# Two node blocks finished ahead of the last edge sums, and a rearranged start of the feed-forward stage

### What is the reference?

```python
x = x + gnn(layernorm(x), ...)                 # RMS norm, @W_down (256), @Wl, @Wr, 4 heads
  msg = xl[src] + xr[dst]                      # 20000 edges and 1250 self-loops
  act = jnp.where(msg > 0, msg, 0.2 * msg)
  e = einsum('ehd,hd->eh', act, att)
  p = jnp.exp(e - segment_max(e, dst)[dst])
  alpha = p / (segment_sum(p, dst)[dst] + 1e-16)
  out = segment_sum(alpha[..., None] * xl[src], dst) @ W_up
x = x + ffn(layernorm(x)[None], ...)[0]
  h = silu(fp4(x) @ fp4(w_gate).T) * (fp4(x) @ fp4(w_up).T)    # 352 wide
  out = fp4(h) @ fp4(w_down).T
```

### What was edited?

- VectorE takes the score sums of blocks 0 and 1 once 79 of the 83 pairs are summed, and works out their shares and joins block 0 while TensorE sums the last four pairs; blocks 2 to 9 follow after the last pair. TensorE's sum of scores of pair 79 waits for that read.
- The self-loops of blocks 2 to 9 are weighed on GpSimd, two blocks at a time, no longer on VectorE.
- Block 0 is normalised, quantised and turned in halves of 512 columns; the residual of block 1 goes between. The order of VectorE's other work in the stage is new, and PSUM banks and waits follow it.
- The block scales of the weight quantiser and their inverses lie in PSUM bank 5 and not in SBUF, so the projection of xr cycles through three banks and not four.

```diff
-XR_BANKS = (4, 5, 2, 3)
-UP_BANKS = ((5, 0), (6, 1), (5, 0), (3, 0)) + ((4, 4),) * (NB - 4)
+XR_BANKS = (4, 2, 3)
+UP_BANKS = ((6, 5), (0, 6), (1, 0), (2, 3)) + ((4, 4),) * (NB - 4)
+XQ_BANKS = ((7, 7), (1, 7)) + ((1, 2),) * (NB - 2)
...
         node_ext = sb("node_ext", [BN, NB, EXT])
         psum = ctx.enter_context(nc.psum_tensor("psum", [P, 8, 512], fp32))
         bank = [psum[:, n, :] for n in range(8)]
+        wq_scale, wq_inverse = bank[5][:, 0:NQ], bank[5][:, NQ:2 * NQ]
...
+            def weigh_self(n):
+                two = slice(2 * n, 2 * n + 2)
+                nc.gpsimd.tensor_tensor(per_head_of(xl_back[:, two, 0:HID]), per_head_of(xl_back[:, two, 0:HID]),
+                                        share_of(1, 2 * n, 2 * n + 2), ALU.mult).then_inc(self_weighed, 2)
+
+            def power(b):
                 one = slice(b, b + 1)
                 pool.wait_ge(f_var_ready, b + 1)
                 nc.gpsimd.tensor_tensor(r_y[:, one], r_a[:, one], r_half[:, one], ALU.pow).then_inc(f_power_ready, 1)
+
+            pool.wait_ge(xl_in, 32)
+            pool.wait_ge(shares_scaled, 2)
+            pool.wait_ge(self_weighed, 2)
+            weigh_self(1)
+            power(0)
+            for n in range(2, NB // 2):
+                weigh_self(n)
+            for b in range(1, NB):
+                power(b)
...
-                nc.scalar.activation(xr_sb[:, b, :], bank[XR_BANKS[b % 4]][0:BN, 0:HID], ACT.Copy,
+                nc.scalar.activation(xr_sb[:, b, :], bank[XR_BANKS[b % 3]][0:BN, 0:HID], ACT.Copy,
...
+            def share_powers(first, last):
+                act.wait_ge(shares_in, 1 if first == 0 else 2)
+                some = shares[:, :, first:last, :]
+                nc.scalar.activation(some, some, ACT.Exp).then_inc(shares_ready, 1)
+
+            def normalise_halves(b):
+                act.wait_ge(norm_in, b + 1)
+                for half in range(2):
+                    columns = slice(half * 512, half * 512 + 512)
+                    nc.scalar.activation(f_y[:, columns], x1[:, b, columns], ACT.Identity, bias=shift[:, b:b + 1],
+                                         scale=r_y[:, b:b + 1]).then_inc(normed, 1)
+
+            def below_half(half):
+                columns = slice(half * 512, half * 512 + 512)
+                act.wait_ge(x_rounding_in, half + 1)
+                nc.scalar.activation(f_w[:, columns], f_v[:, columns], ACT.Copy, scale=1.0 - 2.0 ** -24).then_inc(x_exact, 1)
...
+            share_powers(0, 2)
             attended_out(0)
+            share_powers(2, NB)
             attended_out(1)
-            normalise(0)
+            normalise_halves(0)
             attended_out(2)
-            below_x(0)
+            below_half(0)
+            below_half(1)
             attended_out(3)
-            attended_out(4)
             xqT_out(0)
             normalise(1)
...
-                most, scale = block_numbers(kind, q_max), block_numbers(kind, q_scale)
+                most, scale = block_numbers(kind, q_max), block_numbers(kind, wq_scale)
                 link(nc.vector.tensor_reduce(most, in_blocks(kind, q_in), AX.X, ALU.max, apply_absolute_value=True))
                 link(nc.vector.tensor_scalar(scale, most, 1.0 / 6.0, 1e-12, ALU.mult, ALU.max))
-                mark(nc.vector.reciprocal(most, scale))
+                mark(nc.vector.reciprocal(block_numbers(kind, wq_inverse), scale))
...
-                nc.vector.tensor_tensor(in_blocks(kind, q_v), in_blocks(kind, q_in), per_element(kind, q_max),
+                nc.vector.tensor_tensor(in_blocks(kind, q_v), in_blocks(kind, q_in), per_element(kind, wq_inverse),
...
-                                        per_element(kind, q_scale),
+                                        per_element(kind, wq_scale),
...
-
-            dve.wait_ge(step_summed, PAIRS)
-            dve.wait_ge(xl_in, 32)
...
+            dve.wait_ge(step_summed, PAIRS - 4)
+
+            def node_scores(first, last):
+
+                dve.wait_ge(step_summed, PAIRS - NB // 2 + 1 if first == 0 else PAIRS)
+                some = slice(first, last)
+                sums = bank[5][0:BN, 0:NB * EXT_AT].rearrange("p (b e) -> p b e", e=EXT_AT)
+                nc.vector.tensor_reduce(node_ext[:, some, :], sums[:, some, 0:FLAG].rearrange("p b (k e) -> p b e k", k=3), AX.X,
+                                        ALU.add).then_inc(nodes_read, 1)
+                nc.vector.tensor_scalar(node_absent[:, some, :], sums[:, some, FLAG:PARTS], -1.0, BIG, ALU.add,
+                                        ALU.mult).then_inc(nodes_read, 1)
+                dve.wait_ge(nodes_read, 2 if first == 0 else 4)
+                link(nc.vector.tensor_tensor(node_rise[:, some, :], node_ext[:, some, H:EXT],
+                                             node_absent[:, some, :].broadcast_to([BN, last - first, H]), ALU.add))
+                link(nc.vector.tensor_tensor(node_rise[:, some, :], node_rise[:, some, :], self_score[:, some, :], ALU.subtract))
+                mark(nc.vector.tensor_scalar(shares[:, 0, some, :], node_rise[:, some, :], -FAR, 0.0, ALU.max, ALU.min))
                 settle()
-                nc.vector.tensor_tensor(merged[:, two, :], merged[:, two, :], xl_back[:, two, 0:HID],
-                                        ALU.add).then_inc(attended_ready, 1)
-
-            def attend(n):
-                weigh_sums(n)
-                weigh_self(n)
-                join_self(n)
+                nc.vector.tensor_scalar(shares[:, 1, some, :], node_rise[:, some, :], -1.0, 0.0, ALU.mult,
+                                        ALU.min).then_inc(shares_in, 1)
+
+            def node_shares(first, last):
+                some = slice(first, last)
+                dve.wait_ge(shares_ready, 1 if first == 0 else 2)
+                link(nc.vector.tensor_tensor(node_total[:, some, :], node_ext[:, some, 0:H], shares[:, 0, some, :], ALU.mult))
+                link(nc.vector.scalar_tensor_tensor(node_total[:, some, :], shares[:, 1, some, :], 1e-16, node_total[:, some, :],
+                                                    ALU.add, ALU.add))
+                link(nc.vector.reciprocal(node_total[:, some, :], node_total[:, some, :]))
+                nc.vector.tensor_tensor(shares[:, :, some, :], shares[:, :, some, :],
+                                        node_total[:, some, :].unsqueeze(1).broadcast_to([BN, 2, last - first, H]),
+                                        ALU.mult).then_inc(shares_scaled, 1)
+                dve.wait_ge(shares_scaled, 1 if first == 0 else 2)
+
+            def sums_of(first, last):
+                at = first % 2 * HID
+                return bank[first // 2][0:BN, at:at + (last - first) * HID].rearrange("p (b h d) -> p b h d", b=last - first, h=H)
+
+            def weigh_sums(first, last):
+                some = slice(first, last)
+                nc.vector.tensor_tensor(per_head_of(merged[:, some, :]), sums_of(first, last), share_of(0, first, last),
+                                        ALU.mult).then_inc(sums_weighed, last - first)
+
+            def weigh_self(b):
+                one = slice(b, b + 1)
+                nc.vector.tensor_tensor(per_head_of(xl_back[:, one, 0:HID]), per_head_of(xl_back[:, one, 0:HID]),
+                                        share_of(1, b, b + 1), ALU.mult).then_inc(self_weighed, 1)
+
+            def join_self(first, last):
+
+                dve.wait_ge(sums_weighed, last)
+                dve.wait_ge(self_weighed, 1 + first)
+                some = slice(first, last)
+                nc.vector.tensor_tensor(merged[:, some, :], merged[:, some, :], xl_back[:, some, 0:HID],
+                                        ALU.add).then_inc(attended_ready, last - first)
...
+            def divide_half(half):
+                dve.wait_ge(normed, half + 1)
+                most, scale = half_numbers(q_max, half), half_numbers(q_scale, half)
+                link(nc.vector.tensor_reduce(most, half_blocks(f_y, half), AX.X, ALU.max, apply_absolute_value=True))
+                link(nc.vector.tensor_scalar(scale, most, 1.0 / 6.0, 1e-12, ALU.mult, ALU.max))
+                link(nc.vector.reciprocal(most, scale))
+                nc.vector.tensor_tensor(half_blocks(f_v, half), half_blocks(f_y, half), half_per_element(q_max, half),
+                                        ALU.mult).then_inc(x_rounding_in, 1)
+
+            def round_half(half):
+                dve.wait_ge(x_rounding_in, half + 1)
+                w, m = half_of(f_w, half), half_of(f_m, half)
+                link(nc.vector.tensor_scalar(m.bitcast(i32), half_of(f_v, half).bitcast(i32), 0x7F800000, None,
+                                             ALU.bitwise_and))
+                mark(nc.vector.tensor_scalar(m, m, 1.0, MAGIC, ALU.max, ALU.mult))
+                dve.wait_ge(x_exact, half + 1)
+                link(nc.vector.tensor_scalar(w.bitcast(i32), w.bitcast(i32), 1, None, ALU.bitwise_or))
```

(149 more changed lines are left out.)

### Where does the old version spend its time?

How to read it: one execution, slowest core, us unless ns; L and a number is a source line. 1 busy time by engine, 2 the same in 40 slices (tenths; PEclk the granted TensorE clock), 3 DMA queues, 4 the chain that set the end, 5 groups by cost and what they waited for, 6 DMA issues and landing times.

```text
span 631.9 us, 8365 instructions
## 1 busy us (share of the span) xinstructions
PE 548.6 (87%) x2261; PEld 383.0 (61%) x2262; DVE 494.0 (78%) x937; ACT 216.7 (34%) x468; POOL 178.1 (28%) x188
## 2 busy tenths in 40 slices
PE   2999979798888888885699999668979999999996
PEld 1888857576666656563488888425546555555552
DVE  5766679887797886556798887689988999999833
ACT  1022645454444433333265455023221232221210
POOL 0000577777777777771000000000000000000000
PEclk9999998998999999997599999896979999999999
DMA  9991454545464444341000099800001110011112
GB/s 287 264 235 54 127 154 129 180 140 162 135 182 138 132 119 113 102 110 35 1 0 1 6 252 175 314 0 2 0 0 33 32 33 29 4 33 33 33 32 65
DMA packets 33548, 61.28 MB, mean 97 GB/s; under 512 B 5103, under 2 KB 22124, under 8 KB 33522
## 3 DMA queue, kind: packets, MB, share of 16 engines
q1 hardware_dynamic: 25554, 38.85, 22.7%
q0 software_dynamic: 7968, 22.11, 13.1%
HBM read 50.20 MB, written 10.75 MB: 96 GB/s over the span
## 4 chain that ended last, share of the span: by engine, by line
PE 49%; POOL 22%; DVE 12%; issue 8%; DMA 8%; SPq 1%; ACT 1%; ACTq 0%; DVEq 0%
POOL arena L502 22%; PE psum L1541 13%; PE psum L1608 10%; PE psum L1628 8%; DMA arena<-xl_table,idx 7%; PE psum L1334 6%; PE psum L1588 5%; PE psum L1350 1%; PE psum L1597 1%; PE psum L1550 1%; DVE arena L876 1%; DVE arena L877 1%; DVE arena L868 1%; DVE arena L878 1%; DVE q_max L865 1%
## 5 line engine op out<-in xcount | busy, mean ns | idle before, releaser
L502 POOL DMA_INDIRECT arena<-xl_table,idx x166 | 168.0, 1012 | 63.1 <-issue 48.2
L1438 PE MATMUL psum<-arena,slide 128*128 (+1 forms) x332 | 104.6, 397 | 16.7 <-DMA arena<-xl_table,idx 15.5
L1433 PE MATMUL psum<-xr_all,onehotT 125*128 x332 | 103.6, 393 | 0.0
L1608 PE MATMUL psum<-arena 128*125 128x352 f32 x320 | 99.4, 470 | 1.8 <-ACT arena L713 1.8
L993 DVE SCALAR_TENSOR_TENSOR msg<-psum,att_row 128x512 f32<-128x512 f32 x83 | 56.7, 683 | 52.1 <-PE psum L1438 51.5
L1541 PE MATMUL psum<-arena,scratch 128*125 (+1 forms) x332 | 88.7, 406 | 1.1 <-DVE arena L1122 0.9
L1608 PEld LDWEIGHTS psum<-arena 128*125 128x125 f32 x320 | 61.4, 192 | 40.8 <-issue 7.6
L1438 PEld LDWEIGHTS psum<-arena,slide 128*128 128x128 f32 x332 | 60.5, 193 | 39.5 <-DMA arena<-xl_table,idx 17.4
L510 POOL TENSOR_TENSOR r_y<-r_a,r_half 125x1 f32<-125x1 f32 x10 | 5.8, 584 | 278.2 <-DVE r_a L1236 278.2
L580 ACT ACTIVATE scratch<-psum,part_no 125x256 f32<-125x256 f32 x83 | 39.1, 471 | 106.0 <-PE psum L1423 103.7
L1433 PEld LDWEIGHTS psum<-xr_all,onehotT 125*128 125x128 f32 x332 | 58.1, 194 | 10.5 <-issue 0.4
(11 more groups left out here) (225 smaller groups left out, 684.0 us busy)
## 6 DMA issues: line engine op xcount, KB each, us to landing
arena<-xT SPq DMA_DIRECT2D x5, 1000.0 KB, 12.1
arena<-x SPq DMA_DIRECT2D x5, 896.0 KB
arena<-x SPq DMA_DIRECT2D x1, 4480.0 KB
out<-arena SPq DMA_DIRECT2D x10, 448.0 KB
arena<-gu_table SPq DMA_DIRECT2D x1, 2816.0 KB, 38.4
arena<-xl_table,idx POOLq DMA_INDIRECT x166, 2.8
arena<-f_gu SPq DMA_DIRECT2D x5, 512.0 KB, 5.1
gu_table<-arena SPq DMA_DIRECT2D x5, 512.0 KB
```

Source lines behind the costliest of these rows:

```text
L502: nc.gpsimd.indirect_dma_start(out=gathered[:, s, :], out_offset=None, in_=xl_table[:, :], in_offset=bass.IndirectOffsetOnAxis(ap=idx[:, s ...
L1433: mm(messages_at(g)[:, u * HID:(u + 1) * HID], onehotT[:, g % SLOTS, u, :], xr_all[0:BN, bass.ds(columns[u], HID)], start=True, stop=False)
L1438: last = mm(messages_at(g)[:, u * HID:(u + 1) * HID], ident, row_at(arena[:, :], at if i is None else i * (2 * SPAN * ROW * WORD) + at, HI ...
L1608: last = mm(bank[5 + half][0:BN, 0:INTER], xqT[:, k, :], gu_sb[:, k, half * INTER:(half + 1) * INTER], start=(k == 0), stop=(k == KC - 1))
```

### What were the times without the change?

| | |
|---|---|
| median time | 631.69 us |
| profiled execution: time / span | 633.77 / 631.9 us |
| busy over the span | PE 548.6, PEld 383.0, DVE 494.0, ACT 216.7, POOL 178.1 us |
| 400 to 425 us | PE 16.08, DVE 20.68 us busy, granted clock 0.86 |
| 425 to 464 us | PE 30.84, DVE 36.55 us busy, granted clock 0.86 |
| 464 to 590 us | PE 125.00, DVE 114.03 us busy, granted clock 0.97 |

### What happened to the run time?

Change in run time: -1.0%.

The changed kernel takes 623.62 us, the median of 4 runs (622.71 to 624.83); the kernel before took 630.87 us beside it. The ratio is 0.9896, with a 95% interval of 0.986 to 0.9932: faster by 7.25 us, where 4 were forecast. Against the 21 runs of the kernel before that the experiments are compared with (median 629.25 us) it is 5.6 us. The profiled execution has a span of 623.0 us (before: 631.9); the one of before was among the longer runs of that kernel, so single spans differ by a little more than the medians.

The account below looks back on a forecast made before the run. VectorE was taken to set the pace from the last pair to about 464 us, TensorE afterwards; 3.5 us less VectorE work and 0.5 us less waiting made about 4 us, giving 627.7 us, range 625.0 to 630.5.

Parts of the forecast that it names:

- the term for the scoring stage: Scoring stage: scales in PSUM and the three banks for xr were expected to bring nothing measurable.
- strongest way to the other side: Scoring stage: moves delay VectorE or gathers 0.5 us per weight tile, 6.5 us, ending near 634; slower over 0.3%: chance 0.06.
- The second term: VectorE's stage after the last pair is summed: less work and less waiting for TensorE, together about 4 us.
- 3.5 us less work on VectorE: After the last pair: self-loops 2.7 us, block pair 0's operations 1.0, shares 0.4, less 0.6 for splitting block 0's quantising.
- 0.5 us less waiting for TensorE: Residuals' 2.4 us wait for TensorE: perhaps 0.5 goes, as block 0 reaches TensorE some 4 us earlier.
- four self-loop weighings: After the last pair: four weighings of 0.68 us move from VectorE to GpSimd, saving 2.7 us.
- the pipeline behind the stage: After about 464 us: TensorE bounds it at 19.45 us a block, unchanged, so VectorE's earlier gain reaches the end nearly whole.

### Why the direction was right, and the size and the reason wrong

**The main cause is the place of the weight quantiser's scales, which the prediction dismissed.** It said that the scales in PSUM and the three banks for xr would bring nothing measurable, and saw in them only a risk. With that part alone put into the kernel before, the time fell from 629.25 to 623.51 us, as far as with the whole change (623.62 us). With the whole change but the scales left in SBUF (the three banks kept) the time was 629.44 us, no change. With the inverses alone in PSUM it was 625.92 us, a little over half of the gain.

**The mechanism.** In the scoring stage GpSimd's 166 gathers set the pace, and VectorE quantises weight tiles beside them. A tile's multiplication by per-block scales takes 1.2 us wherever the scales lie. While both of its inputs were in SBUF, a gather that began under it could not go on until it had ended: up to 1.86 us in place of 0.95. With the scales in PSUM no gather of the changed kernel that began under these multiplications took over 0.95 us. Over the stage the gathers' busy time fell from 168.0 to 161.1 us in the two profiled executions, and 6.5 us of longer gathers lay with exactly these two multiplications before and none after. The Trainium skill has the rule in "SBUF — State Buffer", section "Who interferes with whom": a VectorE instruction with two SBUF inputs contends with a GpSimd instruction that reads SBUF, and one with at most one SBUF input doesn't, outside certain modes. The traces here agree, with 1.83 against 0.95 us for gathers, which read their row numbers (idx).

**The step that failed** is thus the term for the scoring stage: the prediction put the moved scales at nothing, without a reason, and they measured 5.7 us. The chain that ended last runs through gathers for 22% of the span before, with single ones of 1.3 to 1.9 us among those of 0.95; the prediction did not ask what kept those waiting. It did name the gathers once, as its strongest way to the other side: the moves might hold them or VectorE up by half a microsecond in each of 13 weight tiles, 6.5 us. The stage was the right one, but the sign was the other, the traces have ten tiles and not 13, and that 6.5 us is also the measured excess is chance.

**The second term: 4 us for the stage after the sums, of which 1.8 appeared.** The prediction added 3.5 us less work on VectorE and 0.5 us less waiting for TensorE. It counted four self-loop weighings as taken off VectorE for nothing. They took GpSimd 1.04 us each, and three of them ran just when VectorE worked out block 0's normaliser. Three operations on one number per partition, with both inputs in SBUF, took 1.00, 0.78 and 0.96 us in place of 0.22, 0.16 and 0.16. With those three GpSimd instructions cut to one feature in 64 the stage took 59.65 us and not 61.85, so the collision costs 2.2 us. Without it the stage is 3.98 us below the 63.63 us of the kernel before, close to the forecast, but partly by luck. VectorE's busy time in it fell by 2.4 us (57.44 to 55.04), not 3.5, and its idle time by 1.6 us (6.19 to 4.61), not 0.5. And in the run with only the inverses moved the same unchanged stage took 62.16 us, against which it would be 2.5 us.

The idle time was mis-sized in large part through TensorE's clock. The residuals of block 0 waited for its projection, eight matmuls:

```profile
405.69 0.65 PE L1581 MATMUL psum<-slide,arena 125*128 125x125 f32 x2 [5.11 <-DVE arena L1216]
406.81 6.45 PE L1588 MATMUL psum<-arena 128*125 128x512 f32 x8 [0.47 <-ACT arena L698]
```

and in the changed kernel:

```profile
394.93 3.70 PE L1687 MATMUL psum<-arena 128*125 128x512 f32 x8 [0.47 <-ACT arena L737]
```

Before, TensorE had stood idle for 5.11 us when block 0 reached it, and from 405.6 to 411 us its granted clock was 0.50 (1.2 GHz). With block 0 joined early that idle time is gone, the clock was 1.00 (2.4 GHz) from 394.9 to 398.7 us, and the residuals' waits for TensorE fell from 2.4 us to none. In the run with the unchanged stage at 62.16 us the same eight matmuls, also behind 5.11 us of idle time, took 4.97 us: most of what separates it from 63.63 us.

**And a little was lost ahead of the stage.** From the first matmul of the sums to VectorE's read after the last pair it took 92.4, 91.5 and 91.9 us in the changed kernel and the two variants made of it, and 90.9, 90.5 and 91.3 us in the kernel before and the two variants made of that: about 1 us more on average. Of this 0.7 us stands in one gap just before the third last pair, which all three traces with the change have (0.70 to 0.71 us) and none of the three others has; the rest is no more than what the first 16 matmuls of the sums vary by (5.2 to 6.3 us). In the changed kernel the gap is:

```profile
390.93 1.12 PE L1637 MATMUL psum<-arena,scratch 128*125 128x256 f32 x4 [0.71 <-issue]
```

It stands behind the new wait of TensorE for VectorE's read of blocks 0 and 1. That this wait keeps TensorE from fetching the next pairs' column numbers in time is likely from its place, but was not tried. So the stage gives 0.3 to 1.8 us, by which execution of the unchanged stage it is measured against, the sums take back 0.7 or more, and the run without the moved scales can't tell what is left from nothing: its time over that of the kernel before is 1.0006, interval 0.9972 to 1.0039.

**What held:** that the pipeline behind the stage runs at 19.45 us a block before and after, so gains ahead of it reach the end. The direction came true too, but not for the reason given: what the prediction rested on gave no measurable gain by itself.

### What carries over to other kernels?

Where GpSimd's gathers set the pace, list VectorE's operations with two SBUF inputs beside them and put one input of each into PSUM if a bank is free: here VectorE got no faster, GpSimd did. The list is not the whole of it, as some operations with one tensor input held gathers up too (1.19 us in place of 0.95). Work given to GpSimd is not free for VectorE: look at what VectorE does in those microseconds, and keep two-input operations of a dependent chain, however small, out of them. When pricing a moved operand, look for spread in the durations of the other engine's instructions (0.95 against 1.83 us), not only at the mean of one's own. And where a block reaches an idle engine early, look at the granted clock there before sizing the wait: the same eight matmuls took 6.45 and 3.70 us.

### What did the runs show that was not expected?

An operation on one number per partition can wait a whole microsecond for another engine: 1.00 us against 0.22, with VectorE shown as busy, so that it stands in the busy column and not as idle time. The other way round it is the same: GpSimd's power of one number per partition took 1.00 us in the changed kernel where a two-input addition of VectorE (0.69 us) had begun 0.13 us before it, and 0.56 us later in the same execution with no such neighbour.

Whether such collisions also make a kernel's times uneven stays open. The kernel before ranged over 6.9 us in 21 runs, and with only the inverses moved to PSUM over 2.0 us in 10; but with scales and inverses both moved, and nothing else, it ranged over 4.8 us in 6.
